# Clearing most of the sort's DRAM tables from the ACT queue inside the sort block

## The diff under test

The clearing of `rec` ahead of the sort is cut to the rows of the first quad (1 of 25). The other 24 quads' rows, the four spill tables and the two tables of sums are cleared by ten transfers that ScalarE issues in the sort block, from a zero buffer of its own, ahead of all its other work there. VectorE waits for the four `rec` transfers after the first quad, and SyncE for the other six at the end of the sort. GpSimd's indirect transfers of later quads come behind VectorE's wait, since VectorE makes their indices.

```diff
@@ load_and_constants
                 for r in rec:
-                    sp.dma_start(r[0:SLOTS, :].rearrange("(b p j) f -> p b (j f)", p=P, j=NT),
-                                 wide_zero[:, :].unsqueeze(1).to_broadcast([P, QUADS, NT * RW])).then_inc(zeroed, 16)
-                    n += 1
-                for spill in spills:
-                    w = spill.shape[1]
-                    sp.dma_start(spill.rearrange("(b p) f -> p b f", p=P),
-                                 wide_zero[:, 0:w].unsqueeze(1).to_broadcast([P, BLOCKS + 1, w])).then_inc(zeroed, 16)
+                    sp.dma_start(r[0:P * NT, :].rearrange("(p j) f -> p (j f)", j=NT), wide_zero[:, :]).then_inc(zeroed, 16)
                     n += 1
                 sp.wait_ge(x_out, 16)
                 sp.wait_ge(zeroed, 16 * n)
@@ sort_pass, memory
+        zero_rows = sb("zero_rows", [P, NT * RW])
+        rec_wiped, spills_wiped = m.dma_sem("sort_rec_wiped"), m.dma_sem("sort_spills_wiped")
@@ sort_pass, sync, at the end
                 sp.wait_ge(wiped, 16 * Q)
+                sp.wait_ge(spills_wiped, 16 * len(spills))
@@ sort_pass, scalar
+                act.wait_ge(ring_made, 6 + Q)
+                for r in rec:
+                    act.dma_start(r[P * NT:SLOTS, :].rearrange("(b p j) f -> p b (j f)", p=P, j=NT),
+                                  zero_rows[:, :].unsqueeze(1).to_broadcast([P, QUADS - 1, NT * RW])).then_inc(rec_wiped, 16)
+                for spill in spills:
+                    w = spill.shape[1]
+                    act.dma_start(spill.rearrange("(b p) f -> p b f", p=P),
+                                  zero_rows[:, 0:w].unsqueeze(1).to_broadcast([P, BLOCKS + 1, w])).then_inc(spills_wiped, 16)
                 act.sem_inc(scattered, RING - 1)
-                act.wait_ge(ring_made, 5 + Q)
@@ sort_pass, vector
                 v.memset(zero_rec[:, :], 0.0).then_inc(ring_made, 1)
+                v.memset(zero_rows[:, :], 0.0).then_inc(ring_made, 1)
...
                 one_quad(0)
+                dve.wait_ge(rec_wiped, 16 * Q)
                 with dve.Fori(0, QUADS - 1) as n:
```

More of the change, by code:

```diff
@@ L147, in _, with load_and_constants @@
                     sp.sem_clear(s)
-def load_and_constants(nc, m, e, a, tables, rec, spills):
+def load_and_constants(nc, m, e, a, tables, rec):
     with ExitStack() as ctx:
@@ L463, in _, with sort_pass @@
                 v.memset(m.ones_b[:, :], 1.0)
-def sort_pass(nc, m, e, attr, rec, stream, tail):
+def sort_pass(nc, m, e, attr, rec, spills, stream, tail):
     with ExitStack() as ctx:
@@ L594, in _ @@
                 sp.sem_inc(stored, 64)
-                sp.wait_ge(ring_made, 5 + Q)
+                sp.wait_ge(ring_made, 6 + Q)
                 load_attrs(0)
@@ L777, in _ @@
                         .then_inc(ring_made, 1)
-                dve.wait_ge(ring_made, 5 + Q)
+                dve.wait_ge(ring_made, 6 + Q)
                 dve.sem_inc(counted, 2)
@@ L2358, in gnn_kernel @@
             e.fields = edges.enter_context(nc.sbuf_tensor("fields", [P, TILES, 4], F32))
-            load_and_constants(nc, m, e, a, tables, rec, spills + sums)
-            sort_pass(nc, m, e, a["attr"], rec, stream, tail)
+            load_and_constants(nc, m, e, a, tables, rec)
+            sort_pass(nc, m, e, a["attr"], rec, spills + sums, stream, tail)
         memory_after_sort(nc, ctx, m)
```

## The program it belongs to

```python
edge_index = jnp.stack([src, dst])
x = _layernorm(x + _L0_gnn_ref(x, src, dst, edge_type_8, ...))       # message by edge type, segment_sum over dst, GRU
x = _layernorm(x + _L1_gnn_ref(x, edge_attr_16, ..., src, dst, 12500))  # weight matrix from the edge's attributes, segment_sum
x = _layernorm(x + _L2_gnn_ref(x, ..., edge_index, edge_type_8))     # two relational convolutions, mean by (dst, type)
x = _layernorm(x + _L3_gnn_ref(x, edge_index, ...))                  # sheaf: householder reflections by edge, sums over src and dst
return x
```

## The kernel as it stood

| what | value |
|---|---|
| median of 3 runs | 16543.52 us |
| profiled execution, its own time | 16567.89 us |
| its span | 16566.0 us |
| mean granted TensorE clock | 0.819 |
| VectorE (DVE) busy | 12449.6 us, 75% |
| TensorE (PE) busy | 11754.8 us, 71% |
| GpSimd (POOL) busy | 8201.2 us, 50% |
| ScalarE (ACT) busy | 7535.1 us, 45% |

### One profiled run, no edit

How to read it: one execution, slowest core, us unless ns; L and a number is a source line. 1 busy time by engine, 2 the same in 40 slices (tenths; PEclk the granted TensorE clock), 3 DMA queues, 4 the chain that set the end, 5 groups by cost and what they waited for, 6 DMA issues and landing times. The chain is left out here.

```text
span 16566.0 us, 459428 instructions
## 1 busy us (share of the span) xinstructions
PE 11754.8 (71%) x158376; PEld 9207.6 (56%) x158377; DVE 12449.6 (75%) x22949; ACT 7535.1 (45%) x16732; POOL 8201.2 (50%) x9079
## 2 busy tenths in 40 slices
PE   1344444444444477779999777767776999999998
PEld 1233333333332355568888655545554888888887
DVE  4567766766666477778888777767776998999998
ACT  1334443333344355445555455545553555555554
POOL 2777777777776688700000088868882111111111
PEclk8555555555555799989999899999997999999998
DMA  8233333333223344422222244444443322233222
GB/s 214 69 91 89 88 92 87 87 87 88 86 86 93 128 181 177 169 94 107 105 109 108 95 176 183 183 158 183 183 183 77 85 84 82 84 84 85 84 84 67
DMA packets 1275957, 1902.81 MB, mean 115 GB/s; under 512 B 808265, under 2 KB 1096603, under 8 KB 1212411
## 3 DMA queue, kind: packets, MB, share of 16 engines
q1 hardware_dynamic: 1150557, 1858.03, 33.6%
q0 software_dynamic: 123008, 41.82, 1.6%
q10 hardware_dynamic: 2078, 0.15, 0.0%
HBM read 1450.03 MB, written 449.46 MB: 115 GB/s over the span
## 5 line engine op out<-in xcount | busy, mean ns | idle before, releaser
L633 POOL DMA_INDIRECT rec<-sort_ring,sort_idx x3712 | 3674.4, 990 | 1784.6 <-issue 1020.1
L1245 DVE TENSOR_TENSOR e_full<-e_feats,e_masks 128x1280 bf16<-128x1280 bf16 x3537 | 2777.1, 840 | 784.6 <-ACT e_feats L1202 407.1
L1145 PE MATMUL e_acc<-e_full,e_st 128*128 128x384 bf16 (+1 forms) x11760 | 2122.2, 327 | 1078.4 <-DVE e_full L1245 1072.0
L1201 ACT CAST e_masks<-e_st 128x1280 bf16<-128x1280 fp8e4 x1179 | 1482.1, 1257 | 1369.7 <-PE e_got L1133 1211.7
L1145 PEld LDWEIGHTS e_acc<-e_full,e_st 128*128 128x128 fp8e4 x11760 | 1067.2, 97 | 1801.8 <-issue 1180.5
L1397 PE MATMUL e_acc<-e_outer,e_sel 128*128 128x272 f32 x7840 | 1896.3, 397 | 3.9 <-DVE e_outer L1492 3.9
L1114 POOL TENSOR_SCALAR e_hi<-iota_b,e_src_hi 128x98 bf16<-128x98 bf16 x1764 | 1769.7, 1003 | 60.0 <-POOL e_src_lo L1110 60.0
L750 PE MATMUL sort_ps_rows<-ident_h,sort_code 128*128 128x128 f16 x7840 | 1067.5, 308 | 1030.1 <-DVE sort_code L867 855.6
L888 DVE TENSOR_SCALAR sort_made<-sort_rows_code,code_of 128x1664 fp8e4<-128x1664 f16 x882 | 1642.9, 1936 | 0.0
L1115 POOL TENSOR_SCALAR e_lo<-iota_b,e_src_lo 128x128 bf16<-128x128 bf16 x1764 | 1629.7, 924 | 0.0
L1397 PEld LDWEIGHTS e_acc<-e_outer,e_sel 128*128 128x128 f32 x7840 | 1458.9, 190 | 281.0 <-issue 4.1
(11 more groups left out here) (452 smaller groups left out, 26552.2 us busy)
## 6 DMA issues: line engine op xcount, KB each, us to landing
e_st<-stream SPq DMA_DIRECT2D x297, 2568.0 KB, 9.1
stream<-sort_made SPq DMA_DIRECT2D x98, 2568.0 KB
e_st<-stream SPq DMA_DIRECT2D x99, 1888.0 KB, 7.3
sheaf_gather<-stream SPq DMA_DIRECT2D x393, 384.0 KB, 3.1
tail<-sort_made SPq DMA_DIRECT2D x98, 660.0 KB
sheaf_by_dst<-tail SPq DMA_DIRECT2D x491, 128.0 KB, 3.0
sheaf_sel<-stream SPq DMA_DIRECT2D x490, 128.0 KB, 2.0
rec<-sort_ring,sort_idx POOLq DMA_INDIRECT x3712
```

Source lines behind the costliest of these rows:

```text
L633: nc.gpsimd.indirect_dma_start(out=rec[q], out_offset=bass.IndirectOffsetOnAxis(ap=idx[:, s, q, c:c + 1], axis=0), in_=ring[:, s, q, c, :] ...
L1145: last = mm(acc[h][:, 0:cols_all], now[:, ST_SEL + j * P:ST_SEL + (j + 1) * P], full[q & 1][:, n, :], start=j == 0, stop=j == NT - 1)
L1201: nc.scalar.copy(masks[q & 1][:, :, :, :], kinds.unsqueeze(3).to_broadcast([P, BATCH, TYPES, D]))
L1245: last = v.tensor_tensor(full[q & 1][:, :, 0:cols].rearrange("p j (t k f) -> p j t k f", t=TYPES, k=3)[:, :, :, k, :], feats[q & 1][:, :, ...
```

## On the chip

Slower: a run takes 1.1% more time than it did.

| | before | after |
|---|---|---|
| median, 10 runs each | 16552.35 us | 16732.56 us |
| range | 16513.38 to 16595.09 us | 16706.58 to 16795.5 us |
| span of the profiled execution | 16566.0 us | 16728.6 us |

The kernel became slower: after over before is 1.0108, with a 95% interval of 1.0091 to 1.0124, which is 151 to 205 us. The spans of the two profiled executions differ by 162.6 us.

A forecast was written before the change was run, and what follows sets the result against it. ScalarE's in-order issues were taken to bound the start: sort open at about 220 us, issues from 229 us for 235 us, keys at 464 in place of 293 us, 171 us later, less a few; 16710 us, range 16640 to 16740 us.

The forecast's parts named there:

- What was gained in the first block: First block: without VectorE's 66.84 us idle on the clearing, about 65 us come off and the sort opens at about 220 us.
- The hold: ScalarE at the sort's start: issuing ten transfers holds it for 24/25 of 79.7, plus 123.5 and 35.4, together 235 us.
- the over-sized term: Record transfers' part of ScalarE's issues: 24/25 of the 79.7 us that they held SyncE's queue.
- When the hold starts and what follows it: Sort start: after 8 us of set-up ScalarE issues at about 229 us; first keys at about 464 us, 171 us later.
- An asynchronous ACT queue as the way to a gain: ScalarE's queue takes the ten transfers without holding its instructions; about 60 us won, 16484 us; chance of faster 0.09.
- The other counter-case: ScalarE's issues run ahead of the data, which only shortens the loss, to about 115 us; no chance of its own.
- The rest of the sort shifts by it: Sort after the first keys: shifts by the 171 us, less a few us.
- VectorE's new wait behind the first quad: Sort, after the first quad: this wait is long fulfilled by the time VectorE reaches it.
- SyncE's new wait at the end of the sort: End of the sort: this wait costs nothing.

## Afterwards

### Why the prediction was right

**The main cause.** The ten clearing transfers stand ahead of ScalarE's work in one in-order stream, and issuing them holds ScalarE for 224.07 us before it can make the first keys. In exchange the first block ends 66.15 us earlier. The first keys come at 454.61 us in place of 293.02 us, 161.59 us later; the profiled executions differ by 162.6 us and the medians by 180 us (151 to 205). With the six spill and sum transfers taken off ScalarE the hold was 67.77 us and the kernel took the time of before within its interval (ratio 1.001, 0.9994 to 1.0026); with all ten left on it but behind the first quad's keys, the loss was 0.37% and not 1.08%.

**What was gained in the first block.** Predicted: about 65 us, since VectorE's chain was through at 218.3 us and idled for 66.84 us on the clearing. Measured: the sort opened at 218.99 us, 66.15 us earlier.

**The hold.** Predicted: 235 us, from the durations that the same transfers had on SyncE's queue. It measured 224.07 us. The record transfers were the over-sized term: 76.5 us were taken and they needed 67.75 us. The spills took 120.73 us (123.5 taken) and the sums 35.59 us (35.4). These are the four record issues before and after (duration in ns: shortest, median, longest):

```profile
L218 SPq DMA_DIRECT2D rec<-wide_zero x4: 8902/21744/27167, 33.1 to 85.7; - x4
L643 ACTq DMA_DIRECT2D rec<-sort_zero_rows x4: 421/20640/25590, 223.9 to 266.1; - x4
```

The shortest is the first of the four. It took 8.90 us on SyncE's queue, behind the loads and stores already issued there, and 0.42 us on ScalarE's. In the changed kernel the first on SyncE's queue takes 8.90 us again, though it now moves a 25th of the data, so those 8.5 us did not come from the size of the transfer.

**When the hold starts and what follows it.** Predicted: the whole 8 us of set-up ahead of the issues, which so start at 229 us, and the keys right behind them at 464 us. Measured: the issues started at 223.93 us, 4.9 us after the sort opened, and 6.5 us passed between the last issue and the first keys, for which the sum had no term. The early start and the gap nearly cancel, by luck. The keys came at 454.61 us, so this part of the shift is 161.6 us and not 171 us.

**An asynchronous ACT queue as the way to a gain.** The counter-case was that ScalarE's queue takes the transfers without holding ScalarE, for 16484 us. It did not happen: ScalarE ran nothing between 223.93 and 454.61 us. The other counter-case was an issue that runs ahead of the data, with a loss of only about 115 us, a figure without a working. The queue does run ahead, by some 40 us of data, but the durations read on SyncE's queue had that lead in them already. The issues held ScalarE for 224.07 us, and the data took about 236 us, from 223.93 us until the last transfer landed at about 460 us (issued at 437.0 us, 23.2 us to landing). Hiding the clearing in the sort is possible in part: cut into pieces of one quad it was at the time of before within its interval (ratio 0.9986), and with most of the pieces on SyncE's queue it was 0.2% faster (0.9965 to 0.9996). The Trainium skill, in "DMA: Bandwidth & Descriptors", section "Issuing engines are not separate DMA queues", says that transfers of all issuing engines run on the same 16 DMA engines and interleave, and that issuing from several engines only saves the sequencer's time of issue, "which is usually small relative to the DMA itself". The runs agree with the first: with the ten transfers behind the first quad's keys, 21 of GpSimd's scatters ran in 40 us beside data at 373 GB/s. The trace of the changed kernel differs on the second: for these large transfers the issues took 224.07 us, nearly as long as the data's 236 us.

**The rest of the sort shifts by it.** Predicted: by the whole amount, less a few us. From first to last scatter it took 5158.1 us before and 5165.5 us after, so the few us had the other sign: nothing was made up and 7.4 us were added. The predicted 16710 us against 16732.56 us is 23 us low; against the median of before that was known then, 16543.52 us, the shift was forecast as 167 us, and 180 us were measured, with an interval that holds 167. VectorE's new wait behind the first quad cost nothing: the record data had landed by about 330 us, and the first scatter of all came only at 465.3 us. SyncE's new wait at the end of the sort cost nothing either, since the last of the other six had landed by about 460 us. The shift to the last scatter is 169.0 us; the rest, up to the 180 us of the medians, is within the spread of the runs. That 167 us came so near is helped by errors of opposite sign: keys 9 us earlier than forecast, and a sort that added 7.4 us where it was to make up a few.

**What the prediction left out.** It treated the clearing as harmless to the sort once ScalarE was free. In the changed kernel that holds, since almost all data has landed by then. Where the clearing did overlap the scatters, with the ten transfers behind the first quad's keys, they ran at 70% of their pace (115 in place of 165 in 215 us). This did not enter the measured change.

### What to carry to other kernels

Transfers that are longer than what their queue takes ahead hold the engine that issues them until most of the data has moved (here 224 of 236 us, with some 40 us taken ahead), so a large transfer belongs on a queue whose engine has nothing to do, or behind the work that others wait for. Before moving work off one critical wait, read what already hides it: here 185 us of the clearing lay beside VectorE's arithmetic (33 to 218 us), and the move gave up nearly all of that to win 66 us. If large transfers must share a stage with small paced ones, cut them so that each short hold is absorbed (with 9.66 us of issues for each quad GpSimd waited for ScalarE 0.3 us in all), and count the slower landings (55.8 us more there). Not run: the spill and sum tables cleared ahead, where their issues end at 169 us and so lie beside VectorE's arithmetic, and only the record tables in pieces.

### What the hardware showed that was not expected

- The rate of the clearing went with the length of its rows: 401 GB/s with 3360-byte rows, 352 with 1088, 285 with 544, and at the end, with the 64-byte rows of the sums, 86 to 129 GB/s, at full DMA engines each time.
- The hold became longer when the sort ran beside it: 242.8 us for the same ten transfers, against 224.07 us alone.
- Small transfers of another queue are slowed by it too: with only the record transfers on ScalarE's queue, the first scatter came 18.69 us after the first keys, against 10.71 us before.
- The stretch behind the last scatter, where the kernels do the same work, took 11104.2 us before, 11097.8 after, and 11071.7, 11080.8, 11056.9 and 11100.8 us in the four experiments. The cause of these 47 us is not shown. They are as large as some of the effects, so the experiments are read by the scatters' start and end.
